# Reordered side work in a fused cross-attention and 4-bit feed-forward kernel, with W2 unpacked by one-input instructions and two weight combinations on GpSimd

**Profile.** The page is one execution under the profiler, slowest core; times in us unless marked ns, Lnnn a source line. Parts: engine busy times, 40 slices in busy tenths (PEclk is TensorE's granted clock), DMA queues, the critical chain, the costliest instruction groups (busy, mean ns, idle before and its releaser), DMA issues. The chain is left out here.

```text
span 1499.7 us, 20102 instructions
## 1 busy us (share of the span) xinstructions
PE 1442.6 (96%) x7105; PEld 725.2 (48%) x7105; DVE 1056.7 (70%) x1758; ACT 493.8 (33%) x874; POOL 704.5 (47%) x635
## 2 busy tenths in 40 slices
PE   8899888999999999999999899999999999999999
PEld 7888753444444444444344344444444444444443
DVE  5777667887878877677765677778877785545533
ACT  4677643333333332222222133333333332111110
POOL 2377654555555554266565345555455542222221
PEclk9999999999999999999899999999999999999999
DMA  5479775556675664368799566666666651675773
GB/s 151 147 195 218 189 172 112 113 113 113 117 116 116 119 119 96 89 164 186 175 235 192 140 159 115 113 116 114 110 116 113 118 117 42 139 142 101 185 130 92
DMA packets 361649, 202.74 MB, mean 135 GB/s; under 512 B 299890, under 2 KB 324174, under 8 KB 361550
## 3 DMA queue, kind: packets, MB, share of 16 engines
q1 hardware_dynamic: 334798, 133.02, 43.6%
q10 hardware_dynamic: 26752, 68.44, 20.5%
HBM read 135.34 MB, written 17.31 MB: 102 GB/s over the span
## 5 line engine op out<-in xcount | busy, mean ns | idle before, releaser
L637 POOL TENSOR_TENSOR w<-wf,w 128x512 f16<-128x512 f32 x302 | 372.9, 1259 | 342.5 <-ACT w L831 342.5
L1067 PE MATMUL bank<-xT,w 128*128 128x512 f16 x1208 | 460.6, 381 | 22.9 <-POOL w L637 11.4
L1068 PE MATMUL bank<-xT,w 128*128 128x512 f16 x1208 | 460.2, 381 | 0.0
L1069 PE MATMUL bank<-xT,w 128*128 128x512 f16 x1208 | 459.9, 381 | 0.0
L831 ACT ACTIVATE w<-wf 128x512 f16<-128x512 f32 (+2 forms) x174 | 158.9, 937 | 465.1 <-PE bank L1069 316.2
L1186 PE MATMUL bank<-w,hbuf 128*128 128x512 f16 x672 | 257.0, 382 | 11.3 <-POOL w L643 11.3
L1187 PE MATMUL bank<-w,hbuf 128*128 128x512 f16 x672 | 256.8, 382 | 0.0
L1188 PE MATMUL bank<-w,hbuf 128*128 128x512 f16 x672 | 256.6, 382 | 0.0
L643 POOL TENSOR_TENSOR w<-w 128x512 f16<-128x512 f32 x88 | 106.0, 1205 | 269.0 <-ACT w L839 268.8
L1403 DVE SCALAR_TENSOR_TENSOR w<-turned,sc 128x512 f32<-128x512 int16 x88 | 105.6, 1200 | 144.3 <-POOL w L643 136.0
L1067 PEld LDWEIGHTS bank<-xT,w 128*128 128x128 f16 x1208 | 118.6, 98 | 176.8 <-issue 13.5
(11 more groups left out here) (125 smaller groups left out, 1494.3 us busy)
## 6 DMA issues: line engine op xcount, KB each, us to landing
sc<-s2T ACTq DMA_DIRECT2D x88, 256.0 KB, 4.3
raw<-in_L_ffn_w_dram SPq DMA_DIRECT2D x84, 256.0 KB, 4.1
sc<-s1T ACTq DMA_DIRECT2D x84, 256.0 KB, 6.2
sc<-s3T ACTq DMA_DIRECT2D x84, 256.0 KB, 4.0
hbuf<-in_x_dram SPq DMA_DIRECT2D x16, 512.0 KB, 5.1
hbuf<-in_ctx_dram SPq DMA_DIRECT2D x16, 512.0 KB, 5.7
x_res<-hbuf SPq DMA_DIRECT2D x16, 512.0 KB, 6.4
raw<-in_L_ffn_w_dram SPq DMA_DIRECT2D x40, 192.0 KB, 3.5
```

The source lines that it names most:

```text
L637: last = nc.gpsimd.tensor_tensor(w[:, j, 1, :], wf_part(part)[:, j], w[:, j, 0, :], ALU.subtract)
L1067: nc.tensor.matmul(dst, w_hi, x_hi, start=start, stop=False, skip_group_check=more)
L1068: nc.tensor.matmul(dst, w_hi, x_lo, start=False, stop=False, skip_group_check=more)
L1069: return nc.tensor.matmul(dst, w_lo, x_hi, start=False, stop=stop, skip_group_check=more)
```

**Timings so far.**

- time before, median of 3 runs: 1505.21 us (1502.02 to 1507.42)
- the profiled execution: its own time, its span: 1501.47 us, 1499.7 us
- mean granted TensorE clock, as a share of 2.4 GHz: 0.985
- PE busy (matmul): 1442.6 us, 96%
- DVE busy (VectorE): 1056.7 us, 70%
- POOL busy (GpSimd): 704.5 us, 47%
- ACT busy (ScalarE): 493.8 us, 33%

**Task.**

```python
# reference, cut: B=16, D=128, L=1024, 8 heads, hidden 2752, groups of 64
x = x + Wo @ concat_heads(softmax(q k^T * scale) v) + bo     # q from layernorm(x); k, v from ctx; attention over D
def dequant_q40(w, s, out_features, in_features):
    msb = w >> 4
    lsb = (w & 15 ^ 8) - 8
    g = jnp.concatenate([msb, lsb], axis=1).reshape(-1, GROUP)   # GROUP = 64
    return (g * s[:, None]).reshape(out_features, in_features)
W1, W3 = dequant_q40(w1, s1, 2752, 1024), dequant_q40(w3, s3, 2752, 1024)
W2 = dequant_q40(w2, s2, 1024, 2752)
xn = layernorm(x)
h = silu(einsum('bsd,hd->bsh', xn, W1)) * einsum('bsd,hd->bsh', xn, W3)
out = x + einsum('bsh,dh->bsd', h, W2)
```

**Modification.**

- Attention: the preparation of the feed-forward (largest scales, powers, turned scales, the second layer normalisation, x split into parts) is spread over other batches, one batch of statistics at a time; the last pair of batches is normalised after batch 10 instead of 11. The transposing DMAs of x move earlier in SyncE's list.
- Prologue of the first pass: scaling, combining, rounding of weight tile 0 are issued at batches 13 and 14 instead of at 14 and after the last batch.
- Gate-and-up step: `S3` and `S4` are made on GpSimd (`third_w`, `fourth_w`); VectorE unpacks its second tile ahead of `make_h`; ScalarE copies the first product ahead of `silu_1`.
- W2: a duo is unpacked by four `tensor_scalar` instructions straight from the loaded words (flip and mask), instead of a packed copy, shift and masks with constant tensors as second input. The upper nibble stays 16 times too large, which the scales (times 1/16) and an offset of -128 instead of -8 undo; `scale_2` becomes two instructions.
- Down projection of the first pass: late W2 duos and first tiles are turned one item earlier, and SyncE takes the x work in reversed order.

```diff
...
-        NORM_AT = {2: 0, 5: 1, 8: 2, 11: 3}
+        NORM_AT = {2: 0, 5: 1, 8: 2, 10: 3}
...
-        LATE = {32: (NT, 0), 34: 2 * DUOS - 4, 35: (NT, 1), 36: 2 * DUOS - 3, 37: (NT + 1, 0), 38: 2 * DUOS - 2,
-                40: 2 * DUOS - 1, 41: (NT + 1, 1)}
+        LATE = {32: (NT, 0), 33: 2 * DUOS - 4, 34: (NT, 1), 35: 2 * DUOS - 3, 36: (NT + 1, 0), 37: 2 * DUOS - 2,
+                39: 2 * DUOS - 1, 40: (NT + 1, 1)}
...
                 load_ctx(1)
+                load_x(2)
...
-                    load_x(b)
+                    if b > 2:
+                        load_x(b)
                     load_ctx(b)
-                    if b == 3:
+                    if b == 6:
...
-                    if b == 9:
-                        sp.wait_ge(s_sc, 7)
+                    if b == 12:
...
-                    if b - 5 in NORM_AT:
-                        for part in "ab":
-                            turn_x(NORM_AT[b - 5], part)
-                    if b - 6 in NORM_AT:
-                        for part in "cd":
-                            turn_x(NORM_AT[b - 6], part)
+                    for pair, part in x_parts(b - 3):
+                        turn_x(pair, part)
                     if b == 12:
                         turn_w((0, 0))
                     if b == 14:
                         turn_w((0, 1))
             keep_residual(12)
-            for part in "abcd":
-                turn_x(NP - 1, part)
+            turn_w((1, 0))
             keep_residual(13)
-            turn_w((1, 0))
             keep_residual(14)
...
-                        for p, at in x_work(k):
+                        for p, at in reversed(x_work(k)):
...
-                o = b % 2
+                o = b % BH
                 pool.wait_ge(s_ln2, 2 * (b + 1))
-                after(pool, s_x2, b - 1)
+                after(pool, s_x2, b - BH + 1)
                 nc.gpsimd.tensor_tensor(rstd2[:, o:o + 1], ln2[:, o, 1:2], neg_half[:, :], ALU.pow).then_inc(s_rstd2, 1)
...
+            def third_w(n):
+                pool.wait_ge(s_w, scaled((n, 1)))
+                after(pool, s_lo["z"], whole(n) - 1)
+                nc.gpsimd.tensor_tensor(wf[:, 4, :], wf[:, 0, :], wf[:, 2, :], ALU.subtract).then_inc(s_s3, 1)
+
+            def fourth_w(n):
+                pool.wait_ge(s_s2, whole(n))
+                nc.gpsimd.tensor_tensor(wf[:, 6, :], wf[:, 1, :], wf[:, 5, :], ALU.subtract).then_inc(s_wz, 1)
+
             def step(n):
                 if not first(n):
                     w_low(n, "y0")
                 w_low(n + 1, "x")
+                if not is_end(n + 1):
+                    third_w(n + 1)
+                    fourth_w(n + 1)
                 w_low(n + 1, "y1")
                 if not first(n):
...
-                if b == 4:
-                    normalise_scales()
-                if b in NORM_AT:
-                    rstd_2(2 * NORM_AT[b])
-                    rstd_2(2 * NORM_AT[b] + 1)
-                for part in x_parts(b):
-                    x_low(part[0], part[1])
+                if 0 < b <= BH:
+                    rstd_2(b - 1)
+                if b in (8, 9):
+                    normalise_scales(b - 8)
+                for pair, part in x_parts(b):
+                    x_low(pair, part)
                 if b - 1 in NORM_AT:
                     combine_x(NORM_AT[b - 1])
+                if b == 13:
+                    third_w(0)
+                    w_low(0, "x")
                 if b == 14:
-                    w_low(0, "x")
-            for part in ("y1", "z", "y0"):
-                w_low(0, part)
+                    fourth_w(0)
+                    for part in ("y1", "z", "y0"):
+                        w_low(0, part)
...
                             w_low(NT, "x")
+                        if k == 37:
+                            third_w(NT)
                         if k == 38:
+                            fourth_w(NT)
                             w_low(NT, "y1")
...
                 w_high(n + 1, "y1")
                 if not first(n):
+                    copy_p1(n)
                     silu_1(n - 1)
-                    copy_p1(n)
                     h_high(n - 1, 1)
...
             for b in range(B):
-                if b in (2, 3):
-                    copy_scales(b - 2)
+                if b in (4, 5):
+                    copy_scales(b - 4)
                 exps(b)
                 if b == last:
                     copy_p1(0)
                 if b < last:
                     copy_v(b + 1)
+                for pair, part in x_parts(b):
+                    if part == "b":
+                        x_high(pair, part)
                 copy_wop(b)
                 if b + 2 < B:
                     norm_1(b + 2)
                 if b in NORM_AT:
                     norm_2(2 * NORM_AT[b])
                     norm_2(2 * NORM_AT[b] + 1)
-                for part in x_parts(b + 1):
-                    x_high(part[0], part[1])
+                for at, pair in NORM_AT.items():
+                    if b == at + 1:
+                        x_high(pair, "a")
+                    if b == at + 2:
+                        x_high(pair, "c")
+                        x_high(pair, "d")
                 if b == 12:
                     act.wait_ge(s_sT_out, 16 * 7)
                     load_sc((0, 0))
                     load_sc((0, 1))
-                if b == 14:
+                if b == 13:
                     w_high(0, "x")
                     load_sc((1, 0))
-            w_high(0, "y1")
-            w_high(0, "z")
-            w_high(0, "y0")
-            load_sc((1, 1))
+                if b == 14:
+                    w_high(0, "y1")
+                    w_high(0, "z")
+                    w_high(0, "y0")
+                    load_sc((1, 1))
...
                 pe.wait_ge(s_xn, b + 1)
-                if b == 3:
+                if b == 5:
                     pe.wait_ge(s_st, 3)
-                if b == 4:
+                if b == 6:
                     pe.wait_ge(s_st, 4)
...
-                if b in (2, 3):
-                    turn_scales(b - 2)
+                if b in (4, 5):
+                    turn_scales(b - 4)
                 project_k(b + 1)
...
-
                 name = stream[g]
-                duo = name in range(4 * DUOS)
                 dve.wait_ge(raw_in[g % 2], loads[g])
                 if g > 0:
                     dve.wait_ge(w_turned[(g - 1) % 2], 16 * ((g - 1) // 2 + 1))
-                if not duo:
+                if name not in range(4 * DUOS):
                     halves = raw[:, g % 2].rearrange("p m r j -> p (m r j)").bitcast(i16).rearrange("p (c j) -> p c j", c=K)
-                    for e, mask in enumerate((0xF0, 0x0F)):
+                    for e, mask in enumerate((UPPER, LOWER)):
                         for c0, c1 in ((0, 5), (5, K)):
                             last = nc.vector.tensor_scalar(nat[:, e * HALF + c0 * G:e * HALF + c1 * G], halves[:, c0:c1, 0:2 * G:2],
-                                                           0x88, mask, ALU.bitwise_xor, ALU.bitwise_and)
+                                                           FLIP, mask, ALU.bitwise_xor, ALU.bitwise_and)
                     last.then_inc(s_unp, 1)
                     return
-                rows = raw[:, g % 2].rearrange("p m r j -> p (m r j)")
-                flip, lower, shift = (consts[:, n:n + 1] for n in range(3))
-                dve.wait_ge(s_w, scalings[g - 2])
-                count = 10 * G
-                packed = turned[:, g % 2, 0:count]
-                nc.vector.tensor_tensor(packed, rows.bitcast(i16)[:, 0:2 * count:2],
-                                        flip.bitcast(i16)[:, 0:1].to_broadcast([P, count]), ALU.bitwise_xor).then_inc(s_pack, 1)
-                dve.wait_ge(s_pack, name + 1)
-                packed = packed.bitcast(i32)
                 i = 2 * (name % DUOS)
-                src = packed.rearrange("p (m r j) -> p m r j", m=2, j=G // 2)
-                dst = nat[:, :].bitcast(i32).rearrange("p (t m e j) -> p t m e j", t=2, m=2, e=4)
-                shape = [P, 2, 2, G // 2]
-                mask = lower.unsqueeze(2).unsqueeze(3).to_broadcast(shape)
+                src = raw[:, g % 2].bitcast(i16)[:, :, :, 0:2 * G:2]
+                dst = nat[:, :].rearrange("p (t m e j) -> p t m e j", t=2, m=2, e=4)
                 for t in range(2):
                     if i + t < END:
-                        low = nc.vector.tensor_tensor(dst[:, t, :, 1:3, :], src[:, :, t:t + 3:2, :], mask, ALU.bitwise_and)
+                        parts = ((dst[:, t, :, 0:4:3, :], src[:, :, t:t + 4:3, :], UPPER),
+                                 (dst[:, t, :, 1:3, :], src[:, :, t:t + 3:2, :], LOWER))
                     else:
-                        low = nc.vector.tensor_tensor(dst[:, t, :, 2:4, :], src[:, :, 3:4, :].to_broadcast(shape), mask, ALU.bitwise_and)
-                low.then_inc(s_high, 1)
-                dve.wait_ge(s_high, 2 * name + 1)
```

(121 more changed lines are left out.)

52 lines of the change are left out of this document (13 added, 39 removed).

**Estimate beforehand.** The prediction took TensorE to bound the kernel, so only gaps and slow clock could be won: 11 + 5 + 5 + 7 = 28 us, less 6 us for new gaps, gives 22 us and 1483 us, between 1466 and 1498 us.

**After the run.** Faster: a run takes 2.4% less time than it did.

The changed kernel takes 1467.12 us (median of 4 runs, 1466.85 to 1475.07) where the kernel before takes 1506.32 us (1502.02 to 1508.37): a ratio of 0.9756, 95% interval 0.9716 to 0.9796. It is faster, by 39 us in the medians. The profiled executions have spans of 1465.5 and 1499.7 us, so the two traces have 34.2 us to explain.

A forecast was written before the change was run, and what follows sets the result against it.

The forecast's parts named there:

- What bounds the kernel: Whole kernel: TensorE, busy almost everywhere; no matmul added or removed, so only gaps and slow clock can be won back.
- The sum: Whole kernel: gains of 11 + 5 + 5 + 7 = 28 us, less 6 us for new gaps, leave 22 us.
- the prediction's 22.4 us: Down projection: two kinds of W2 unpacking instruction take 22.4 us for eight duos, nearly all of it off VectorE.
- The gate-and-up term: Gate-and-up steps: the copy ahead of the SiLU removes most of TensorE's 6.7 us wait for it, say 5 us.
- The down projection: Down projection: shorter W2 unpacking wins 7 of 21.5 us of idle time and clock; gaps are partly transposing-DMA waits.
- The prologue: Prologue, 195 to 240 us: weight tile 0 made a batch or more earlier wins 11 of 16 us.
- Attention: Attention, 60 to 195 us: spreading out the side work wins 5 of 14 us.
- The 6 us that the prediction took off for new gaps: Where work moved: some of the gain comes back as new gaps, put at 6 us.
- The rival: About 40 steps: GpSimd's added operations make low parts 0.8 us late each, adding 32 us, 1515 us; slower had chance 0.06.

The follow-up runs named there:

- run 7105: Not a follow-up run: the words say that both kernels, before and after the change, execute 7105 matmuls.

**Why the prediction of 1483 us had the right side and too small a gain.**

**What bounds the kernel: right.** The prediction said that TensorE bounds it, that no matmul is added or removed, and that only gaps and slow clock can be won. Both kernels run 7105 matmuls. Whole idle time of TensorE fell from 57.1 to 36.9 us (1499.7 less 1442.6; 1465.5 less 1428.6), and the loss to a clock below full from 22.5 us (0.015 of the span) to 16.1 us (0.011). That is 26.6 of the 34.2 us between the two traces; the other 7.6 us are in time that counts as busy, and these counts do not divide it further.

**The main cause of the 39 us** is VectorE's unpacking, in two parts, which stand in different stages: the earlier place of the second unpack in a gate-and-up step (15.6 of the 34.2 us in the traces, 6.7 in the first pass and 8.9 in the second) and the form of W2's unpacking and scaling (10.7 us, in the first down projection).

**The sum was partly lucky.** Measured against the terms of the prediction, attention gave about 1 us where 5 were foretold and the prologue about 7 where 11 were; the gate-and-up steps gave 15.6 us where 5 were foretold and the down projection 10.7 where 7 were. Two terms were too large by 8 us together and two too small by 14, and 1467.12 us lies only 1 us inside the predicted 1466 to 1498 us.

The form of W2's unpacking first. In the kernel before, six two-input instructions of four kinds, with constant tensors, stood between the scaling of one item and that of the next, and the next item's low part was late for TensorE. In the changed kernel, four one-input instructions take 0.9 us where GpSimd leaves them alone. From 620 to 700 us, in the first down projection, the unpacking fell from 35.0 to 7.1 us, while the scaling grew from 21.7 to 35.7 us, so the prediction's 22.4 us "nearly all of it off VectorE" came to 14.9 us of VectorE's busy time. VectorE in the kernel before and then after, for one duo (start us and us):

```profile
681.09 0.82 DVE L1325 TENSOR_TENSOR turned<-raw,consts 128x640 int16<-128x640 int16 x1
681.95 1.48 DVE L1336 TENSOR_TENSOR nat<-turned,consts 128x128 int32<-128x128 int32 x2
683.46 0.49 DVE L1341 TENSOR_TENSOR turned<-turned,consts 128x320 int32<-128x320 int32 x1
683.99 0.49 DVE L1345 TENSOR_TENSOR nat<-turned,consts 128x128 int32<-128x128 int32 x2
684.40 1.08 DVE L1403 SCALAR_TENSOR_TENSOR w<-turned,sc 128x512 f32<-128x512 int16 x1
```

```profile
684.56 0.88 DVE L1346 TENSOR_SCALAR nat<-raw 128x256 int16<-128x256 int16 x4
687.07 1.18 DVE L1405 SCALAR_TENSOR_TENSOR w<-turned,offset,sc 128x256 f32<-128x256 int16 x2 [1.64 <-POOL w L635]
```

With the old form of unpacking and scaling W2 put back, and the late blocks at their old items as it needs, the kernel took 1490.28 instead of 1467.12 us, and its first down projection 257.7 instead of 239.7 us. With only the schedule of the late blocks put back it took 1464.73 us, and with only SyncE's old order 1465.61 us: those two parts of the change are worth nothing that can be measured. The 18.0 us between 257.7 and 239.7 us are more than the 10.7 us that the stage won, so the old form fits the rest of the changed kernel worse than it fitted the kernel before; and which part of the new form does the work is not shown.

Then the place of the second unpack in a gate-and-up step. It was the last but two of VectorE's tasks in a step, and the first unpack of the next step had to wait until the DMA had transposed what the second had written into `nat`. In the kernel before, SyncE issues that DMA at 1042.58 us and VectorE can go on at 1052.50 us:

```profile
1042.58 1.25 SPq L449 DMA_TRANSPOSE turned<-nat  x1
```

```profile
1046.15 0.69 DVE L1429 TENSOR_TENSOR tmp<-bank,tmp 128x512 f32<-128x512 f32 x1
1052.50 1.40 DVE L1316 TENSOR_SCALAR nat<-raw 128x320 int16<-128x320 int16 x4 [5.66 <-DMA turned<-nat]
1053.81 1.28 DVE L1369 SCALAR_TENSOR_TENSOR wf<-turned,sc 128x512 f32<-128x512 int16 x2
1055.19 0.69 DVE L1385 TENSOR_TENSOR wf<-wf 128x512 f32<-128x512 f32 x1
```

What follows in VectorE's list is then late too: the sums, the SiLU, ScalarE's copy behind it, and at 1057.6 us TensorE falls idle for 3.0 us. Moving the second unpack ahead of the four tasks in front of it, as the only edit to the kernel before, brought 1508.90 us to 1485.69 us (15.9 us in the traces) and cut VectorE's wait for the transposing DMA in the second pass's steps from 44.3 to 1.6 us, and those steps from 401.3 to 391.8 us. The two parts don't add up with the others to exactly 39 us, since each size depends on what else is in place.

**The gate-and-up term: mis-sized threefold, and read at the last link of the chain.** The prediction gave these steps 5 us, for ScalarE's copy ahead of the SiLU, because TensorE waited 6.7 us for that copy. The second pass's steps won 8.9 us and the first pass's 6.7 us, 15.6 us in all. The copy was the last link of a chain that began at VectorE's wait for the DMA: with the second unpack early and the copy behind the SiLU again, the kernel took 1468.3 us, within 1 us or so of the changed kernel. The step that failed is that the releaser named in TensorE's waits was taken for the cause, and VectorE's own waits, 85.8 us for the transposing DMA over the whole span, were not followed. The three edits of the step also cover for each other: with the late unpack alone the kernel took 1473.41 us, with S3 and S4 alone back on VectorE 1467.99 us, and with all three undone 1488.89 us. So while the unpack is late, the copy's place and the offload do count, 15 us together; the copy's place as the only edit to the kernel before was not tried, and what it would have won there stays open.

**The down projection: mechanism right, size too small.** The prediction counted 7 us for the shorter unpacking, because it put part of the gaps down to the DMA. It was 10.7 us in the traces. That the DMA has a part is so: in the first down projection of the kernel before, VectorE waits 8.3 us for it ahead of a W2 scaling and 11.8 us ahead of a W2 unpack.

**The prologue: mis-sized, 11 us foretold, about 7 us measured.** Between 195 and 240 us TensorE's waits for the first weight tiles fell from 11.0 to 6.1 us, which is 4.9 us, and its time at half clock around them from 10.2 to 6.8 us, which is worth half of the difference, 1.7 us. By the table of stages, with the waits put where they belong, it is 7.0 us (3.7 + 1.9 + 1.4). (All idle time of that window fell by less, from 10.95 to 8.02 us, since a wait of 1.9 us in attention's last batch falls into it after.) Tile 0 is ready earlier, but tile 1 is not: a gap of 6.1 us for its low part stands at about 217 us where one of 5.6 us stood at about 225 us.

**Attention: 5 us foretold, about 1 us measured, as the rest of two larger terms.** The first fp16 product starts 6.4 us earlier, but 3.7 us of that are the prologue's wait for weight tile 0 ahead of it, and 1.9 us of attention's own waits fall behind it after. At batch 11 the changed kernel is 10.8 us ahead. It loses part of that at 143 us, where TensorE is idle for 3.1 us and then at half clock for 6.8 us. Then VectorE, in batch 13, meets the scaling of tile 0 ahead of its own reciprocals, and waits for the scales that ScalarE's queue has only just asked for. VectorE after (start us and us, idle before in brackets):

```profile
172.14 1.29 DVE L1368 SCALAR_TENSOR_TENSOR wf<-turned,sc 128x512 f32<-128x512 int16 x2 [6.04 <-DMA sc<-s1T]
174.23 1.29 DVE L1368 SCALAR_TENSOR_TENSOR wf<-turned,sc 128x512 f32<-128x512 int16 x2 [0.80 <-issue]
175.44 0.17 DVE L1311 RECIPROCAL hbuf<-hbuf 128x4 f32<-128x4 f32 x1
```

TensorE was idle for 6.1 us behind it, up to 176.8 us, and its clock was halved for 10.2 us from 172.7 us on. With these two scalings moved behind the batch's copies the kernel took 1460.68 us, 6.4 us less, and attention ended 7.1 us earlier. The 6 us that the prediction took off for new gaps are of this kind; they ate up most of what attention had won.

**The rival did not come in.** It had GpSimd late by 0.8 us a step, from two more operations. GpSimd's busy time from 240 to 600 us rose from 187.1 to 245.5 us, and VectorE waited 30.0 us for S3 in the second pass's steps, but TensorE waited 0.8 us for a low part there. GpSimd had slack, as the prediction argued; but with the unpack early the offload did not pay either: VectorE had been busy for 312.7 of the 401 us of the second pass's steps before, and waited 44.3 us there for the transposing DMA.

The second pass's steps have nearly nothing more to give: the median from the start of one of their matmuls to the next is 216 ns after, and their 1812 matmuls at that pace take 391 of the 392.4 us. The Trainium skill, page "TensorE: Matmul & The Clock Gate", section "Wait — 56ns, not 53.3ns?", gives 215.7 ns from start to start for matmuls of 512 columns at full clock. The trace agrees, with its 216 ns.

**What to carry to other kernels.**

Follow a wait of the bounding engine back through the lists of the engines that feed it until you reach one that waits for a transfer, and then ask where in its own list the instruction stands that lets that transfer start: here moving one unpack ahead of four tasks of the same engine was worth 23 us (16 us in the traces), and once it was moved, giving work to a less busy engine was worth nothing. When edits are tried one by one by taking them out, several may look worthless because they cover for each other; take them out together too, and put the likeliest in alone. Work that is moved earlier on an in-order engine must not meet a wait for a load there: put it behind what the bounding engine needs next.

**What the runs showed of the hardware.**

- VectorE's instructions stretch beside GpSimd's, those with one input too. In the changed kernel the pair of W2 scalings takes 1.19 us at 666.35 us, when GpSimd's last instruction had ended, and 3.05 us at 671.53 us, beside two of GpSimd. The four one-input unpacks of a duo take 0.88 us at 674.42 us, with a gap in GpSimd's work, and 2.84 us at 568.90 us, beside GpSimd's subtractions for the low parts. VectorE in two windows, then GpSimd in the same two:

```profile
666.35 1.19 DVE L1405 SCALAR_TENSOR_TENSOR w<-turned,offset,sc 128x256 f32<-128x256 int16 x2 [2.90 <-POOL w L635]
671.53 3.05 DVE L1405 SCALAR_TENSOR_TENSOR w<-turned,offset,sc 128x256 f32<-128x256 int16 x2 [3.99 <-POOL w L635]
674.42 0.88 DVE L1346 TENSOR_SCALAR nat<-raw 128x256 int16<-128x256 int16 x4
...
568.90 2.84 DVE L1346 TENSOR_SCALAR nat<-raw 128x256 int16<-128x256 int16 x4
```

```profile
671.35 1.27 POOL L599 TENSOR_TENSOR wf<-wf 128x512 f32<-128x512 f32 x1
672.58 1.52 POOL L600 TENSOR_TENSOR wf<-wf 128x512 f32<-128x512 f32 x1
...
569.27 3.48 POOL L629 TENSOR_TENSOR w<-wf,w 128x512 f16<-128x512 f32 x3 [0.67 <-ACT w L840]
```

  The one-input form is thus not immune; it is short. The Trainium skill, page "GPSIMD Engine Reference", section "1. Specifications", says that the two engines share their interfaces to SBUF, with contention for VectorE instructions with two SBUF inputs or in a 2-port perf mode. The rows agree for two inputs, and for these one-input copies if they ran in such a mode, which the trace does not name. The early second unpack has a price that may be of this kind: the scalings of W1 and W3 tiles grew from 1060 to 1279 ns each, and GpSimd's low parts from 1259 to 1331 ns. With the unpack early it is not the work given to GpSimd: with that unpack moved as the only edit to the kernel before they take 1283 and 1342 ns, with S3 and S4 back on VectorE in the changed kernel 1281 and 1337 ns, with the late unpack alone 1186 and 1252 ns, and with all three step edits undone 1040 and 1239 ns.
- The length of a gap alone does not tell the granted clock behind it. In the kernel before, a gap of 2.3 us at 725 us was followed by 13.7 us at 1.2 GHz, and one of 3.0 us at 1058 us by none below 2.4 GHz.
- A transposing DMA of one 128 x 1024 int16 tile held VectorE off its source until 9.9 us after its issue (1042.58 to 1052.50 us), though the queue spent 1.25 us on it.
